# Attention score products as four column tiles of 32, over another order of attention steps

**Profile.** One profiled execution on the slowest core, in us unless ns is written; L12 is line 12 of the kernel. 1 busy time (PEld: TensorE's weight loads), 2 busy tenths in 40 slices (PEclk: granted clock), 3 DMA queues, 4 the chain that ended last, 5 costly groups with the idle time before them and its releaser, 6 DMA issues.

```text
span 252.2 us, 4985 instructions; the slowest of 8 cores (247.2 to 252.2 us)
## 1 busy us (share of the span) xinstructions
PE 224.1 (89%) x1783; PEld 118.1 (47%) x1783; DVE 179.0 (71%) x599; ACT 132.6 (53%) x303; POOL 68.6 (27%) x135
## 2 busy tenths in 40 slices
PE   6858999888939999989999999989999949789995
PEld 2428867633514333333335444434445626368672
DVE  7997695467839999999899999881100345886943
ACT  3720494243320175457576658873999913203932
POOL 5882550034560151400130014013115240105000
PEclk9995999999976999999999999997999986999999
DMA  3971000000354414130010100000000000000000
GB/s 98 312 225 42 1 1 3 0 0 23 113 148 165 138 42 105 41 116 31 5 47 0 53 0 4 2 3 3 2 3 3 0 0 3 0 0 4 1 3 21
DMA packets 6774, 11.08 MB, mean 44 GB/s; under 512 B 2172, under 2 KB 4572, under 8 KB 6493
## 3 DMA queue, kind: packets, MB, share of 16 engines
q1 hardware_dynamic: 6749, 10.76, 13.8%
HBM read 8.86 MB, written 1.70 MB: 42 GB/s over the span
## 4 chain that ended last, share of the span: by engine, by line
PE 57%; DVE 16%; ACT 9%; issue 7%; DMA 4%; POOL 3%; SPq 2%; DVEq 0%
PE psum L1062 38%; PE psum L1375 13%; DVE parts_cmp L651 4%; ACT shared L945 4%; DVE hidden L857 3%; ACT shared L1024 3%; DVE slots_t L671 2%; DMA rb<-in_rb 2%; DMA q<-qk_parts 1%; PE psum L1385 1%; POOL rstd L510 1%; PE psum L1150 1%; DVE mx L857 1%; DVE stats L622 1%; DMA qk_parts<-parts_cmp 1%
## 5 line engine op out<-in xcount | busy, mean ns | idle before, releaser
L857 DVE CUSTOM_DVE_ANT_0 hidden<-psum,diagmask 128x128 bf16<-128x128 f32 (+7 forms) x128 | 89.1, 754 | 9.0 <-PE psum L1062 7.5
L1024 ACT ACTIVATE shared<-psum 128x512 f32<-128x512 f32 x144 | 78.0, 608 | 26.6 <-PE psum L1062 25.5
L1062 PE MATMUL psum<-k,q 72*128 72x512 bf16 (+1 forms) x192 | 50.0, 338 | 6.0 <-DMA q<-qk_parts 4.2
L1062 PE MATMUL psum<-q,k 75*128 75x512 bf16 (+2 forms) x192 | 47.7, 328 | 1.9 <-DVE mx L857 1.3
L1375 PE MATMUL psum<-shared,v 128*32 128x256 f32 (+1 forms) x640 | 41.0, 377 | 2.7 <-POOL shared L582 2.7
L1062 PE MATMUL psum<-ones 128*128 128x512 bf16 x123 | 38.5, 425 | 2.1 <-DVE ones L785 2.1
L582 POOL TENSOR_SCALAR_AFFINE_SELECT shared<-shared 128x512 f32<-128x512 f32 x32 | 19.8, 635 | 53.0 <-ACT shared L1024 52.8
L1062 PEld LDWEIGHTS psum<-k,q 72*128 72x128 bf16 x192 | 15.8, 100 | 29.6 <-DVE mx L857 16.2
L1062 PEld LDWEIGHTS psum<-q,k 75*128 75x128 bf16 x192 | 16.2, 97 | 26.2 <-ACT shared L1024 14.1
L1375 PEld LDWEIGHTS psum<-shared,v 128*32 128x32 f32 x640 | 16.8, 111 | 19.8 <-issue 10.6
L868 DVE RECIPROCAL zrec<-psum 128x16 f32<-128x16 f32 x8 | 2.0, 256 | 27.0 <-PE psum L1385 27.0
(11 more groups left out here) (198 smaller groups left out, 315.5 us busy)
## 6 DMA issues: line engine op xcount, KB each, us to landing
k<-qk_parts SPq DMA_DIRECT2D x24, 96.0 KB
q<-qk_parts SPq DMA_DIRECT2D x24, 96.0 KB
qk_parts<-parts_cmp SPq DMA_DIRECT2D x12, 128.0 KB, 2.9
masks<-in_masks SPq DMA_DIRECT2D x1, 1024.0 KB, 7.4
rope_c<-in_rope SPq DMA_DIRECT2D x1, 1024.0 KB
xa<-in_x SPq DMA_DIRECT2D x2, 256.0 KB, 2.9
fw<-in_fw SPq DMA_DIRECT2D x2, 256.0 KB, 6.2
fwo<-in_fwo SPq DMA_DIRECT2D x1, 256.0 KB, 6.1
```

The source lines that it names most:

```text
L857: V.tensor_tensor_reduce(out=junk_v[:, x % 3, 0:n], in0=psum[:, first_bank:first_bank + (n + 511) // 512].rearrange("p a c -> p (a c)")[:, ...
L1024: A.activation(p_buf[:, e % CHUNKS_KEPT, n * m:n * m + n, 0:512 // n], bank(BANK_OF["st", e, m][0]).rearrange("p (j q) -> p j q", j=n), AC ...
L1062: return M.matmul(out, w, m, start=start, stop=stop)
```

**Starting point.**

| what | value |
|---|---|
| time, median of 3 runs | 253.63 us (252.67 to 254.65) |
| profiled execution: its time | 253.96 us |
| profiled execution: span of the slowest core | 252.2 us (cores 247.2 to 252.2) |
| PE (TensorE matmul) busy | 224.1 us, 89%, 1783 matmuls |
| PEld (TensorE weight load) busy | 118.1 us, 47% |
| DVE (VectorE) busy | 179.0 us, 71% |
| ACT (ScalarE) busy | 132.6 us, 53% |
| POOL (GpSimd) busy | 68.6 us, 27% |
| mean granted TensorE clock, slowest core | 0.953 |

**Task.**

```python
def _L0_attn_ref(x, Wq, bq, Wk, bk, Wv, bv, Wo, bo):
    ...
    q = q * cos + rotate_half(q) * sin
    k = k * cos + rotate_half(k) * sin
    scores = jnp.einsum('bhqd,bhkd->bhqk', q, k) / jnp.sqrt(jnp.asarray(hd, x.dtype))
    causal = jnp.tril(jnp.ones((T, T), dtype=bool))
    scores = jnp.where(causal, scores, jnp.asarray(-jnp.inf, x.dtype))
    attn = jax.nn.softmax(scores, axis=-1)
    out = jnp.einsum('bhqk,bhkd->bhqd', attn, v)
    ...
x = x + 0.5 * _L0_ffn_ref(_layernorm(x, axis=-1), ...)
x = x + _L0_attn_ref(_layernorm(x, axis=-1), ...)
x = x + 0.5 * _L0_ffn_ref(_layernorm(x, axis=-1), ...)
```

**Change tried.** The score products of both kinds are issued as four products of 32 weight columns, each into its own 32 partitions of the same bank. The order of the attention steps is another one; the bank of each chunk is written out in a second string, and four steps of the output projection and the next norm, which stood at fixed distances behind a computed step, are now letters of the order (`T`, `J`, `n`), or the last step (`o_rows`). Work and numbers computed are the same.

```diff
--- before.py
+++ after.py
@@ -88,8 +88,6 @@
 
 PIECE = 256
 
-BEHIND = ((5, "o_turn"), (11, "o_proj"), (16, "o_norm"), (26, "o_rows"))
-
 SCORE_BANKS = (4, 5)
 LATE_BANKS = (0, 2)
 
@@ -122,23 +120,30 @@
 
 
 
+
 STEPS = (
-    "ttttttwtwttwtwtwttwtwtwttwtwtwtxtwtwtmwttwtwtwttwtwtwststswstxssktstspsktstmwtkptptptsststsstskpttssptktssptxp"
-    "ktmtpptttsstzsststspssttssppstststsstppptxststspmtsstptksstpststpkstsstkstsppststszststppptsxstztmstspppststst"
-    "sstppstststssktpppstststksstskpptstxtstttstsppmsttsttsttspptststttstsxttspssttttsppmsttsttsttkstssppxkppmsszss"
-    "skspppssszsssppssssppsssssppsssspkpssspkpsskssppssskspppsksszsskspppsksszsssppkpkppz")
+    "ttttttwtwttwtwtwttwtwtwttwtwtwtxtwtwtmwttwtwtwttwtwtwststswstxstksstpmststkstpkptsstptsstwstksstpptstspkttsptx"
+    "ktmtptptztsstsstsspststspststspststspststsppxststszkmtsstppststksppkststsppststsppststspststszststsppsxtstspst"
+    "stmpkststsppssppkssttkspppststszststsppststspststtsppxtststttsttspststtppkmsttsttstttspxsktstttpkststttsttsppt"
+    "ststpsxsszssppmsssspppmssssppssssskpppskssssskpppsksssppssszkssskTpppksssJssszpkppknppz")
+BANKS = (
+    "01010101010101010101010101010101010101010101010101010101010101010101010101010101010101010101010101010101010101"
+    "012301230123012301230123012301230123012301")
 
 
 def attention_plan():
 
-    names = {"t": "tile", "s": "st", "p": "pv", "m": "max", "x": "split", "k": "hide", "z": "zt", "w": "warm"}
+    names = {"t": "tile", "s": "st", "p": "pv", "m": "max", "x": "split", "k": "hide", "z": "zt",
+             "T": "o_turn", "J": "o_proj", "n": "o_norm"}
     todo = {"t": [(u, a) for u in range(len(UNITS)) for a in range(TILES)],
             "s": [(e, m) for e in range(len(ORDER)) for m in range(HG // HEADS_AT_ONCE[e])],
             "p": [(e, n) for e in range(len(ORDER)) for n in range(len(pieces(e)))],
             "k": [(e, 0) for e in range(len(ORDER)) if diagonals(e)]}
+    for kind in "TJn":
+        todo[kind] = [(1, 0)]
     for kind in "mxz":
         todo[kind] = [(u, 0) for u in range(len(UNITS))]
-    steps, bank_use, bank_of, takings = [], {n: 0 for n in SCORE_BANKS}, {}, 0
+    steps, bank_use, bank_of, takings = [], {n: 0 for n in SCORE_BANKS + LATE_BANKS}, {}, 0
     for kind in STEPS:
         if kind == "w":
             steps.append(("warm", 0, 1))
@@ -146,16 +151,12 @@
         u, n = todo[kind].pop(0)
         steps.append((names[kind], u, n))
         if kind in "sm":
-            if not todo["t"] and len(bank_use) == len(SCORE_BANKS):
-                bank_use.update((late, 0) for late in LATE_BANKS)
-            to = min(bank_use, key=lambda k: bank_use[k])
+            to = (SCORE_BANKS + LATE_BANKS)[int(BANKS[takings])]
             takings += 1
             bank_of[names[kind], u, n], bank_use[to] = (to, bank_use[to]), takings
         elif kind == "p" and (not todo["p"] or ORDER[todo["p"][0][0]][0] != ORDER[u][0]):
             steps.append(("evac", ORDER[u][0], 0))
-    early = max(n for n, step in enumerate(steps) if step[0] == "max" or step == ("zt", LAST_OF[1], 0)) + 1
-    for behind, what in reversed(BEHIND):
-        steps.insert(early + behind, (what, 1, 0))
+    steps.append(("o_rows", 1, 0))
     return steps, bank_of
 
 
@@ -1304,6 +1305,12 @@
             pe.wait_ge(turned_taken, 2)
             keep_warm(4, 6)
 
+            def by_columns(to, lo, hi, w, m):
+
+                for c in range(4):
+                    last = M.matmul(psum[32 * c:32 * c + 32, to, lo:hi], w[:, 32 * c:32 * c + 32], m, start=True, stop=True)
+                return last
+
             def score_tile(u, a):
                 h, g = UNITS[u]
                 i, j = HB * h + a % HB, a // HB
@@ -1319,8 +1326,8 @@
                 n = 128 * (i + 1)
                 for lo in range(0, n, 512):
                     hi = min(n, lo + 512)
-                    last = mm(bank(first_bank + lo // 512, 0, hi - lo), q_set[0:STACK, g, h, j, 128 * i - TH * h:128 * i - TH * h + 128],
-                              k_set[0:STACK, g, lo // TH, j, 0:hi - lo])
+                    last = by_columns(first_bank + lo // 512, 0, hi - lo, q_set[0:STACK, g, h, j, 128 * i - TH * h:128 * i - TH * h + 128],
+                                      k_set[0:STACK, g, lo // TH, j, 0:hi - lo])
                 last.then_inc(tile_ps, 1)
 
             def turn_max(u):
@@ -1349,8 +1356,8 @@
                 at = 0
                 for j in range(HEADS_AT_ONCE[e] * m, HEADS_AT_ONCE[e] * (m + 1)):
                     for kb, q0, w in CHUNKS[h][c]:
-                        last = mm(bank(to, at, at + w), k_set[0:ROWS, g, kb // HB, j, 128 * (kb % HB):128 * (kb % HB) + 128],
-                                  q_set[0:ROWS, g, h, j, q0 - TH * h:q0 - TH * h + w])
+                        last = by_columns(to, at, at + w, k_set[0:ROWS, g, kb // HB, j, 128 * (kb % HB):128 * (kb % HB) + 128],
+                                          q_set[0:ROWS, g, h, j, q0 - TH * h:q0 - TH * h + w])
                         at += w
                 last.then_inc(st_ps, 1)
 
```

**Effect.** Run time went up by 3.1%.

The changed kernel takes 262.2 us (median of 4 runs, 260.34 to 271.72) against 253.78 us before: a ratio of 1.031 with a 95% interval of 1.0223 to 1.0397. It is slower, where faster was forecast. The 271.72 us is a slow execution, in which two cores of one die show a lower clock, and the ratio goes by the other three, whose median is 261.24 us. The profiled execution has a span of 258.6 us on its slowest core, core 6, and 252.9 to 258.6 us over the cores.

The account below looks back on a forecast made before the run. VectorE and TensorE were taken as full while the row maxima last, ScalarE as the bound after about 170 us. 253.6 - 5.3 - 1 + 0.3 = 247.6 us, range 243.0 to 252.5.

Parts of the forecast that it names:

- everything in column tiles of one size: Attention stage: TensorE's switching between full-array products and 32-column tiles mostly goes, freeing some 7 to 10 us of its time.
- Streaming unchanged: Attention stage, TensorE: four bf16 tiles of 512 columns side by side should take as long as one full product.
- ten fewer exponentials at the end: After the last score tile, where ScalarE bounds: 40 exponential chunks instead of 50, at 0.53 us each, saving 5.3 us.
- may stay: Slow-clock stretch after 170 us, behind the row maxima (granted clock 0.83): it may remain; no gain was counted.
- The way to the other side: Tile stretch: 1,152 further loads and products make TensorE issue-bound, adding 8 to 10 us, end 257 us; slower over 1%: 0.09.
- 5.3 + 1 - 0.3: Forecast gain: 5.3 us from fewer late exponentials, 1 from less VectorE waiting in the tile stretch, less an unexplained 0.3.

**Why the prediction was wrong.**

The forecast was 247.6 us, between 243.0 and 252.5; the kernel took 262.2.

**The main cause.** The attention stage opens behind 2.0 to 4.5 us in which TensorE is idle, and its granted clock is then at the low level, 1.2 GHz. In the kernel before it is back at 2.4 GHz by 76 to 80 us, while 22 full-width warming products run between the first score tiles. The change tiles the scores and leaves the warming products full. Now every warming product of the opening stands between two changes of shape, about 0.11 us each, and the clock does not rise: it stays at 0.50 until 108 to 111 us on six cores and until about 120 and 124 us on the other two. All products of the stretch take twice as long (four tiles of 512 columns 0.43 us instead of 0.22), and VectorE waits for them: 21.0 us ahead of its maxima on core 0, against 8.7 with the warming products tiled as well. With these tiled, and nothing else touched, the clock was up at 79 us and the kernel took 241.25 us; with the first score tiles left full instead, 241.74. The mixed opening and its low clock therefore cost about 21 us, more than all that the change gains. At most 22 x 2 x 0.11 = 4.8 us of them, an estimate, are the changes of shape themselves; the rest is the low clock. Core 0 lost 253.7 - 238.2 = 15.5 us by it; the kernel's time is that of the core whose clock comes back last. The reverse shows it too: full score products in the new order took 244.83 us, and 277.45 (one run) with only the warming products tiled, by one core whose clock came back at about 155 us; each of the other seven ended 13 to 16 us later than with full warming products (255.0 to 258.6 us against 240.5 to 242.7). Rows count as well: warming products tiled like the scores, but over 72 rows instead of 128, left the clock at 0.50 until about 104 us or later on every core (267.47 us).

**What the prediction said of the tiling.** Its step was: with "everything in column tiles of one size", the switching between full products and tiles goes, and gives TensorE some 7 to 10 us. That step failed. It counted the switches that the value products made and did not see that the warming products, in the same plan, were not of that size. Where the premise held, the mechanism was right: among the score tiles a visit to the value products lost its fixed 0.14 us, and four went on taking 0.215 us. With the clock kept up, tiling lowers the time in which weight loads wait for nothing from 13.2 to 6.8 us (core 0, 75 to 165 us), but the kernel only from 244.83 to 241.25 us, 3.6 us, as VectorE is nearly full in that stretch too.

**Streaming unchanged.** The prediction had four tiles side by side take as long as one full product. Right: four tiles of 512 columns took 0.43 us at the low clock, like one full product.

**The new order: ten fewer exponentials at the end, 5.3 us.** The direction was right and the term was mis-sized. The order alone gained 9 us. On core 0 the part behind the last maximum shrank by 81.6 - 68.9 = 12.7 us and the part before it grew by 98.7 - 95.7 = 3.0. Of the 12.7, 5.3 are the ten exponentials. Up to the last exponential another 2.9 went, nearly all of it one wait of ScalarE for 2.60 us behind 32 value products that took 3.31 us at the low clock. That stretch of low clock the prediction had down as one that may stay; in the new order the clock is at 1.00 there. The last 4.5 us lie behind the last exponential, where the prediction had not looked: TensorE's wait for GpSimd fell from 2.71 to 0.16 us, as the new order puts a step of the next norm behind the last zeroing of a diagonal and no longer ahead of it, and the products behind that wait no longer run at 0.50 (four transposes 0.66 us instead of 1.12).

**The way to the other side.** The prediction's slower case, 257 us, was that four times as many instructions would bind TensorE by issue. That is refuted: with all of them, and 66 products more for the tiled warming, the kernel took 241.25 us, and the stretch of the maxima was shorter with them (96.0 us) than with full ones in the same order (98.7).

**The sum.** With the clock kept up, both parts together give 254.07 - 241.25 = 12.8 us, where 6.0 had been forecast (5.3 + 1 - 0.3, the 0.3 without a row behind it); the mixed opening took about 21 us away. The granted clock stood in the rows that the prediction read, and it took one slow stretch, behind the maxima, as one that "may stay". Whether the change could make a slow stretch longer was never asked.

**What stays open.** Why cores of the same kernel get the clock back at such different times (108 to 124 us; with full scores and tiled warming products one core only at about 155) was not tried; with tiled warming products over 72 rows the cores spread likewise, from 104 to 147 us. No run had the pauses of 0.11 us without the changes of shape, so it is not shown by which of the two a mixed opening keeps the clock low. Nor was it separated, in the low stretch behind the opening, how much is due to products over 72 and 75 rows and how much to where they lie.

**What to carry to other kernels.**

When products are cut into column tiles, cut everything that runs among them, the warming products first: a full product between tiled ones costs a pause on either side, and in the opening of a stage this mixture can decide when the clock comes back. Read the granted clock in every stage of both kernels before anything else: TensorE shown 100% busy at 0.50 needs twice the time for its products. And price an order of steps by the waits at its end, on every engine that follows the order, and not only by the number of steps moved.

**What the runs showed of the hardware.**

- A full PE column in the profile does not bring the clock back. On the slowest core of the changed kernel TensorE was shown busy 10.00 of 10 us from 90 to 120 us at 0.50; in the kernel of full scores with tiled warming products one core was at 0.50 from 80 to 150 us, busy for all but 0.08 us of it. The Trainium skill, "TensorE: Matmul & The Clock Gate", Part 1, says that "the default state is throttled, and activity releases the throttle". The first half agrees with the openings here, at 0.50 behind 2.0 to 4.5 idle us; the second did not hold for these cores as far as a full busy share goes, and the measurement decides.
- A low stretch also followed a shorter idle one: on core 0 of the kernel before TensorE was idle for 1.25 us, until 169.43 us, and the clock was at 0.50 from 171 to 173 us.
- In one pair of runs the rows of the operands made a difference. Tiled warming products over 128 rows were followed by a rise at 79 us. The same products over 72 rows, with the same starts, left the clock of that core at 0.50 until about 113 us, with no core's clock up before about 104 (241.25 against 267.47 us).
- Once up, in the kernel with tiled warming products over 128 rows, the clock was 1.00 on average from 82 to 200 us with all score and value products in column tiles of 32, over 72 and 75 rows for the scores.
- A change between full width and column tiles costs about 0.11 us at the low clock and, by the fixed part of a visit to the value products before, 0.14 us for the way in and out at the high one.
